# Four dense units of a graph layer's edges: built in both layers instead of gathered in the second

### Which function is being tuned?

```python
def _graph_conv(x, W, edge_src, edge_dst, edge_weight, n_nodes):
    support = x @ W
    msg = support[edge_src] * edge_weight[:, None]
    return jax.ops.segment_sum(msg, edge_dst, num_segments=n_nodes)
...
h = _graph_conv(features, W1, edge_src, edge_dst, edge_weight, n)
out = _graph_conv(h, W2, edge_src, edge_dst, edge_weight, n)
...
xn = _layernorm(x, axis=-1)
x = x + _L0_gnn_ref(xn, edge_weight, W1, W2, src, dst) + _L0_mix_ref(xn[None], ...)[0]
x = x + _L0_ffn_ref(_layernorm(x, axis=-1)[None], ...)[0]
```

### What was edited?

The kernel has 29 dense units, NX, instead of 25. The four new ones are the last 120 of the gathered chunks: layer 1 still gathers them (34 gathered units, 204 steps, as before), and layer 2 gathers 29 units (174 steps). Layer 2's program begins with four units that are built as in layer 1 and applied at once to `h1`, with no slab stored or loaded, and with 0, 7, 8 and 9 gather steps beside them; then come the 25 loaded units with 6 steps each (before: none beside the first and 8 or 9 beside each other). The end of layer 1 (last placements, leftover rows, `s_acc`) now stands within the first of the four builds. The accumulator of layer 2, `t0s`, is cleared by GpSimd instead of VectorE. The ring has four step buffers until the last of the four builds is done, then six. Tables of the dense chunks grow from 750 to 870 columns.

```diff
+NB = 4
+NX = NU + NB
+GU2 = GU - NB * KB // UG
+STEPS2 = GU2 * QK
...
+        BSTEPS = (0, 7, 8, 9)
+        FIRST2 = [sum(BSTEPS[:j]) for j in range(NB)] + [sum(BSTEPS) + (STEPS2 - sum(BSTEPS)) * j // NU for j in range(NU + 1)]
...
+        def steps_of(d):
+
+            return (STEPS * d // NU, STEPS * (d + 1) // NU) if d < NU else tuple(FIRST2[d - NU:d - NU + 2])
...
+        def unit_of(d):
+
+            return NB + d if d < NU else d - NU
...
+        ring, used, held = [[], []], [0] * RING2, [None] * RING2
+        for layer, n in enumerate((STEPS, STEPS2)):
+            for s in range(n):
+                b = s % RING if layer == 0 or s < sum(BSTEPS) else (s - sum(BSTEPS)) % RING2
+                ring[layer].append((b, used[b], held[b]))
+                used[b] += 1
+                held[b] = STEPS * layer + s
...
@@ sync
-            sp.wait_ge(s_bmm, NU * KB + CREDIT)
+            sp.wait_ge(s_acc, 1)
+            for c in range(NC):
+                sp.dma_start(block_rows(h1_d, c), block_sb(t1s, c)).then_inc(s_h1, 16)
+            for i in range(NU, NX - TABS):
+                sp.wait_ge(s_bev, i * KB + KB)
+                turn_tables(i + TABS)
+
+            sp.wait_ge(s_bmm, NX * KB + CREDIT)
...
@@ gpsimd
-                b, _, size = ring_of(s, layer)
-                if s >= size:
-                    pool.wait_ge(s_hu, STEPS * layer + s - size + 1)
+                b, _, before = ring[layer][s]
+                if before is not None:
+                    pool.wait_ge(s_hu, before + 1)
+                elif layer:
+                    pool.wait_ge(s_bmm, NX * KB + CREDIT)
...
             all_rows(0, xn_d)
+            pool.wait_ge(s_ap, CT * NU)
+            pool.memset(t0s[:], 0.0).then_inc(s_t0z, 1)
             pool.wait_ge(s_h1, 16 * NC)
 
-            for s in range(STEPS):
+            for s in range(STEPS2):
                 gathers(s, 1, h1_d)
...
@@ tensor
-            for i in range(NU):
+            for d in range(NX):
                 for m in range(KB):
-                    build_chunk(i, m)
-                    if m == dense_at[0][i]:
-                        place_dense(i - 1, 0)
-                    all_gathered(steps_at(i, "m", m, 0), 0)
+                    build_chunk(d, m)
+                    if d == NU and m == ends_at:
+                        place_gathered(GU - 1, 0)
+                    if m == dense_at[d]:
+                        place_dense(d - 1)
+                        if d == NU:
+                            first, n_rows = first_row(pe)
+                            steps = total(pe)
+                            all_rows(0, first, n_rows, steps)
+                    all_gathered(steps_at(d, "m", m), layer_of(d))
+                if d == NU:
+                    pe.wait_ge(s_acc, 1)
                 for p in range(CT):
-                    apply(i, p, t0s, 0)
-                    all_gathered(steps_at(i, "p", p, 0), 0)
-            first, n_rows = first_row(pe)
-            steps = total(pe)
-            place_gathered(GU - 1, 0)
-            place_dense(NU - 1, 0)
-            all_rows(0, first, n_rows, steps)
+                    apply(d, p, t1s if layer_of(d) else t0s)
+                    all_gathered(steps_at(d, "p", p), layer_of(d))
```

More of the change, by code:

```diff
@@ L57 @@
 DC = NU * KB
+CB = C0 - NB * KB
+DX = NX * KB
 NCH = C0 + DC + 2
@@ L79 @@
 assert KV * KVT + 1 == T and KVT == NU - 1
+assert GU2 * UG == CB and DX == NB * KB + DC and NX % 2 == 1
 assert KB % 2 == 0 and EARLY_LO <= LR and EARLY_MV <= MR and QK % HK == 0 and FG * P <= HB * HK * P
@@ L144, in gps_layer @@
         h1_d = dram("h1_d", [NP, D])
-        tab_d = dram("tab_d", [P, 2 * DC])
-        off_d = dram("off_d", [1, DC], I32)
+        tab_d = dram("tab_d", [P, 2 * DX])
+        off_d = dram("off_d", [1, DX], I32)
         slab_d = dram("slab_d", [NU * P, T * P])
@@ L167, in gps_layer @@
         flo = sb("flo", [1, 2], I32)
-        t0_i = sb("t0_i", [P, GU + NU], I32)
-        drow = sb("drow", [P, 2, GU + NU])
+        t0_i = sb("t0_i", [P, GU + NX], I32)
+        drow = sb("drow", [P, 2, GU + NX])
         hots = sb("hots", [P, HB * HK * P])
@@ L197, in gps_layer @@
         dkr = sb("dkr", [P, GU * QT])
-        dk0 = sb("dk0", [P, GU + NU])
+        dk0 = sb("dk0", [P, GU + NX])
         reg = sb("reg", [P, 6])
@@ L211, in gps_layer @@
         iotaw = build[:, LR * P + MR * WT:]
[L213 to L216, removed]
+        SCRATCH = NCH + 4 * DX
+        tab = t1s[:, NCH + DX:NCH + 3 * DX]
+        lo, nkey = tab[:, 0:DX], tab[:, DX:2 * DX]
+        off = t1s[:, NCH + 3 * DX:SCRATCH].bitcast(I32)
         dgr = build[0:MMP, 0:MMC * P].bitcast(I32).rearrange("p (c e) -> p c e", e=P)
@@ L222, in gps_layer @@
         dsti = t1s[:, 0:NCH].bitcast(I32)
-        srcd = t1s[:, NCH:NCH + DC].bitcast(I32)
+        srcd = t1s[:, NCH:NCH + DX].bitcast(I32)
         g0 = T * P
         ext = pa[:, g0:g0 + 2 * NCH].bitcast(I32).rearrange("p (c m) -> p c m", m=2)
[L226 to L229, removed]
+        bp = build[:, 3600:3600 + DX]
+        src_i = build[:, 4480:4480 + DX].bitcast(I32)
+        exc = build[:, 0:DX]
+        dtmp = build[:, 2460:2460 + NX]
         gmx = build[:, 900:900 + GU * QT]
@@ L386, in gps_layer, with layer_of, steps_at @@
         SLOT2 = (("p", 0), ("p", 1), ("p", 2), ("p", 3), ("p", 4), ("p", 5), ("p", 6), ("p", 3), ("p", 6))
[L388 to L393, removed]
+        BSTEPS = (0, 7, 8, 9)
+        FIRST2 = [sum(BSTEPS[:j]) for j in range(NB)] + [sum(BSTEPS) + (STEPS2 - sum(BSTEPS)) * j // NU for j in range(NU + 1)]
+        def layer_of(d):
+            return 0 if d < NU else 1
+        def steps_of(d):
+            return (STEPS * d // NU, STEPS * (d + 1) // NU) if d < NU else tuple(FIRST2[d - NU:d - NU + 2])
+        def steps_at(d, where, n):
+            first, after = steps_of(d)
             assert after - first <= len(SLOT1)
-            slots = sorted((SLOT2 if layer else SLOT1)[:after - first])
+            slots = sorted((SLOT1 if d < NX else SLOT2)[:after - first])
             return [first + k for k, slot in enumerate(slots) if slot == (where, n)]
@@ L402, in gps_layer @@
             for p in range(CT):
-                before = STEPS * i // NU + sum(len(steps_at(i, "m", m, 0)) for m in range(KB))
-                before += sum(len(steps_at(i, "p", q, 0)) for q in range(p))
+                before = STEPS * i // NU + sum(len(steps_at(i, "m", m)) for m in range(KB))
+                before += sum(len(steps_at(i, "p", q)) for q in range(p))
                 if made < STEPS // HK and HK * (made - HB) + HK <= before:
@@ L408, in gps_layer, with free_for_dense @@
         assert made == STEPS // HK
[L410 to L418, removed]
+        def unit_of(d):
[7 more added lines that the diff above has]
+                held[b] = STEPS * layer + s
+        def free_for_dense(d, where, last, behind):
             for at in range(last[0], last[1]):
-                so_far = STEPS * i // NU if not layer else STEPS * max(i - 1, 0) // (NU - 1)
+                so_far = steps_of(d)[0]
                 near = []
                 for n in range(KB if where == "m" else CT):
-                    for s in steps_at(i, where, n, layer):
+                    for s in steps_at(d, where, n):
                         if n < at:
@@ L431, in free_for_dense @@
             assert False
-        dense_at = [[None] + [free_for_dense(i, layer, "mp"[layer], ((5, 24), (1, 6))[layer], (4, 1)[layer])
-                              for i in range(1, NU)] for layer in range(2)]
+        dense_at = [None] + [free_for_dense(d, "mp"[d >= NX], ((5, 24), (1, 6))[d >= NX], (4, 1)[d >= NX])
+                             for d in range(1, NX + NU)]
+        ends_at = 2
         def build_banks(i):
@@ L442, in build_banks @@
             for m in range(KB):
-                if i > 0 and m == dense_at[0][i] + 1:
+                if i > 0 and m == dense_at[i] + 1:
                     banks.append((7, 4)[i % 2])
@@ L449, in build_banks @@
             return use, wait
-        build_at = [build_banks(i) for i in range(NU)]
+        build_at = [build_banks(i) for i in range(NX)]
         def chunk_at(m):
@@ L595, in _ @@
                 sp.wait_ge(s_slab[p], 16 * NU)
-                sp.wait_ge(s_ap, CT * (NU - 1) + p + 1)
+                sp.wait_ge(s_ap, CT * (NX - 1) + p + 1)
                 slab_load(0, p)
-            sp.wait_ge(s_acc, 1)
-            for c in range(NC):
-                sp.dma_start(block_rows(h1_d, c), block_sb(t1s, c)).then_inc(s_h1, 16)
             for i in range(NU):
                 for p in range(CT):
-                    sp.wait_ge(s_ap, i * CT + CT * NU + p + 1)
+                    sp.wait_ge(s_ap, i * CT + CT * NX + p + 1)
                     if i < NU - 1:
@@ L610, in _ @@
                         xn_load(u + 2, u % 2)
-            sp.wait_ge(s_ap, 2 * CT * NU)
+            sp.wait_ge(s_ap, CT * (NX + NU))
             def x_load(u):
@@ L745, in all_rows @@
```

(139 more changed lines are left out.)

22 lines of the change are left out of this document (9 added, 13 removed).

### What does the profiler show before the change?

How to read it: one execution, slowest core, us unless ns; L and a number is a source line. 1 busy time by engine, 2 the same in 40 slices (tenths; PEclk the granted TensorE clock), 3 DMA queues, 4 the chain that set the end, 5 groups by cost and what they waited for, 6 DMA issues and landing times. The chain is left out here.

```text
span 3139.8 us, 47974 instructions
## 1 busy us (share of the span) xinstructions
PE 2688.8 (86%) x14412; PEld 1985.4 (63%) x14413; DVE 1375.2 (44%) x3748; ACT 1361.7 (43%) x2953; POOL 1909.9 (61%) x2005
## 2 busy tenths in 40 slices
PE   0999999999999999898888888888977748999950
PEld 0576666666676676665565565555656738889940
DVE  7656656556555655432222223222216751111138
ACT  4887888888888885000000000000004523434422
POOL 1766666666666666377777777777762672222236
PEclk6999999999999999999999899998989979999975
DMA  7455455455455455766566666656542454454365
GB/s 237 140 175 173 135 177 174 136 174 174 139 168 178 140 168 184 247 194 184 181 187 185 187 183 181 184 181 187 182 131 73 134 181 134 154 153 147 115 192 165
DMA packets 268416, 527.05 MB, mean 168 GB/s; under 512 B 58823, under 2 KB 155086, under 8 KB 268096
## 3 DMA queue, kind: packets, MB, share of 16 engines
q0 software_dynamic: 88848, 240.99, 25.5%
q1 hardware_dynamic: 155312, 259.08, 25.3%
q10 hardware_dynamic: 24064, 24.62, 2.5%
HBM read 394.15 MB, written 131.79 MB: 168 GB/s over the span
## 5 line engine op out<-in xcount | busy, mean ns | idle before, releaser
L731 POOL DMA_INDIRECT pa<-xn_d,srcs x816 | 785.4, 963 | 385.6 <-issue 212.1
L731 POOL DMA_INDIRECT pa<-h_d,srcs x544 | 526.5, 968 | 195.7 <-issue 162.1
L1031 PE MATMUL bank<-t1s,pa 128*128 128x256 f32 x2450 | 612.5, 406 | 0.7 <-DVE scr L1283 0.7
L1031 PE MATMUL bank<-t0s,pa 128*128 128x256 f32 x2450 | 556.0, 383 | 7.3 <-DVE pa L1436 7.1
L1031 PEld LDWEIGHTS bank<-t1s,pa 128*128 128x128 f32 x2450 | 492.1, 206 | 104.3 <-issue 33.1
L1031 PEld LDWEIGHTS bank<-t0s,pa 128*128 128x128 f32 x2450 | 459.4, 190 | 103.4 <-issue 42.8
L1019 PE MATMUL bank<-build 128*128 128x343 f32 x1500 | 467.0, 459 | 63.3 <-DVE build L1418 61.0
L1436 DVE TENSOR_TENSOR pa<-bank,pa 128x343 f32 x750 | 372.1, 511 | 270.2 <-ACT pa L842 126.0
L837 ACT ACTIVATE build<-build,ones 128x343 f32<-128x343 f32 x750 | 436.4, 582 | 24.4
L835 ACT ACTIVATE build<-build,tabs 128x343 f32<-128x343 f32 x750 | 425.1, 567 | 33.0 <-issue 27.4
L1019 PEld LDWEIGHTS bank<-build 128*128 128x128 f32 x1500 | 277.2, 190 | 229.7 <-issue 95.4
(11 more groups left out here) (259 smaller groups left out, 2594.6 us busy)
## 6 DMA issues: line engine op xcount, KB each, us to landing
slab_d<-pa SPq DMA_DIRECT2D x175, 448.0 KB, 5.6
pa<-slab_d SPq DMA_DIRECT2D x175, 448.0 KB, 3.6
pa<-in_w ACTq DMA_DIRECT2D x32, 512.0 KB
pa<-in_w SPq DMA_DIRECT2D x32, 512.0 KB, 3.7
pa<-ys_d SPq DMA_DIRECT2D x109, 130.0 KB
pa<-xn_d,srcs POOLq DMA_INDIRECT x816
pa<-eo_d SPq DMA_DIRECT2D x49, 256.0 KB, 4.3
pa<-h_d,srcs POOLq DMA_INDIRECT x544
```

What stands on the lines that cost most here:

```text
L731: pool.indirect_dma_start(gath2[b * QT + j], None, table, bass.IndirectOffsetOnAxis(ap=srcs[:, n:n + 1], axis=0)).then_inc(s_g[b], 16)
L1031: ins = pe.matmul(app[i % 2][:, 0:D], slab3[:, s, :], table[:, s * D:(s + 1) * D], start=s == 0, stop=s == T - 1)
```

### What were the times without the change?

| | before |
|---|---|
| time, median of 3 | 3136.27 us |
| span of the profiled execution | 3139.8 us |
| TensorE (PE) busy | 2688.8 us, 86% |
| GpSimd (POOL) busy | 1909.9 us, 61% |
| VectorE (DVE) / ScalarE (ACT) busy | 1375.2 / 1361.7 us |
| last dense applies of layer 1 in | 1265 to 1270 us |
| dense applies of layer 2 | from within 1280 to 1290 us, none after 2340 us |
| TensorE waits for gathered rows, 1230 to 2330 us | 91.5 us (ring in `pa`), 40.5 us (ring in `build`) |

### What happened to the run time?

Faster: a run takes 2.2% less time than it did.

The changed kernel took 3067.06 us (median of 4 runs, 3064.41 to 3068.99), against 3137.8 us for the kernel before beside it: a ratio of 0.9777, 95% interval 0.9766 to 0.9789. The profiled executions have spans of 3139.8 us before and 3067.0 us after, 72.8 us apart.

The account below looks back on a forecast made before the run. Gathers on GpSimd bound layer 2 before, TensorE after: loaded units start near 1470 us, 25 x 31.8 = 795 us ends the layer near 2265, some 75 us earlier, less 3 us for tables: 3066 us, 8 times in 10 between 3038 and 3103.

Parts of the forecast that it names:

- The prediction's sum: Layer 2 with the change: 25 loaded units start near 1470 us, take 31.8 us each, and end the layer near 2265.
- The clock: TensorE in layer 2's loaded units: full clock assumed, so an apply costs 22.2 us where it cost 24.5.
- The start of the loaded units: Layer 2 after its four builds: near 1266 + 174 + 16 + 14 = 1470 us.
- The turn between the layers: Between layers 1 and 2: about 14 us stay, because the last rows and the sum h1 are still waited for.
- The waits in the builds: Four units built in layer 2: 2.5 us of waits for each, beside a build of 18.7 us.
- The loaded units: The 25 units of layer 2 whose slabs are loaded: 31.8 us each, 795 us in all.
- TensorE's own work: A loaded unit of layer 2: 36.7 us less 2.2 us, times 22.2 / 24.5, that is 31.3 us.
- jitter: Loaded units of layer 2: allowance that takes the unit from 31.3 us of TensorE to 31.8 us.
- some 75: End of layer 2: near 2265 us where the applies ran to about 2340, some 75 us earlier.
- The 3 us for longer tables at the start: Start of the kernel: longer tables cost 3 us.
- The way to a slower kernel: Layer 2: gather waits stay, clock held at 0.92, about 36 us a unit, kernel about 3168 us; chance of slower 0.06.
- The stages behind: After layer 2: these stages only shift in time.

### Why was the prediction right, and where its terms were off?

The forecast was 3066 us, between 3038 and 3103; 3067.06 us were measured.

**The main cause.** Before the change, layer 2 was limited by the pace at which GpSimd issues gathers, one each 1.27 us. With 120 gathers left out of the kernel before and nothing else changed, the layer ended 151.1 us earlier, 1.26 us a gather; the prediction charged GpSimd 1.27 us a gather, 152 us in all. The DMA engines were not full at that pace (their share was 0.61, and 0.69 in the changed kernel). The four units that take their place are about 165 us of TensorE work, and they come nearly free only as long as the gathers are the limit: added on top of all 816 gathers they moved the end of layer 2 by 29.5 us. Both together gave 72.8 us and not 151.1 - 29.5 = 121.6 us, since without the 120 gathers TensorE becomes the limit (300.00 us busy in 300) and its added work no longer fits into waits. The prediction's sum stands on this turn of limits: it took 30.5 us of GpSimd and 31.3 us of TensorE for a unit whose slab is loaded, and let TensorE set the time.

**The clock.** The prediction took the full clock for the loaded units, because layer 1, where it took TensorE to be never idle (it is busy 398.21 of 400 us there), had 1.00. It came: 1.00 for 0.92, and an apply of 22.5 us for 24.5. But the clock was not what the kernel before paid for. 107 us of repeated TensorE work in its layer 2 raised the clock to 0.97 and left the time where it was (ratio 0.9994, interval 0.9984 to 1.0003). In the changed kernel TensorE is the limit, and there the 2.0 us less for each apply are part of the sum. The Trainium skill ("TensorE: Matmul & The Clock Gate", section "What's actually happening") says that the throttled clock is the default and that activity releases it; the trace agrees, with 0.92 at 259.67 us busy in 300 and 1.00 at 300.00.

**The start of the loaded units.** Predicted near 1470 us, and measured at 1469.0. Two terms in it were off and cancelled, and that is luck. The turn between the layers was put at 14 us; it took 21.6 us of TensorE (a wait of 15.8, 3.8 for the leftover row's matmuls, 2.0 for two placements), because clearing the accumulator on GpSimd held up a VectorE instruction on the path: with the clearing on ScalarE the wait of 15.8 us was 6.8. The waits in the builds were put at 2.5 us a unit, 10 us in all; they were 65.7 - 63.3 = 2.4 us in all four.

**The loaded units.** Predicted 31.8 us each; they took (2274.4 - 1469.0) / 25 = 32.2 us, 10 us more over 25 units, with no waits for gathers. The undersized term was TensorE's own work, put at 31.3 us (the other 0.5 us were for jitter): the prediction scaled all of it by the ratio of the apply at either clock, 22.2 / 24.5, but in layer 2 after, the apply itself costs 22.5 us, and of the rest the projection hardly shrank (a matmul of it went from 614 to 606 ns, one of an apply from 405 to 382).

**The end of the layer.** Not in the prediction at all: before, the last gathers trailed behind the last apply, with a wait of 6.1 us, and 25.5 us passed from the last apply's end (2336.9 us) to the next stage. After, 15.2 us pass. The row of that wait before:

```profile
2344.14 1.08 PE L1045 MATMUL sums<-build,hots 128*32 128x256 f32 x8 [6.13 <-DMA build<-h_d,srcs]
```

These 10 us cancel the 10 us above. The applies alone ended 62.5 us earlier (2274.4 for 2336.9 us), where the prediction had some 75. The 3 us for longer tables at the start did not show: the first apply of layer 1 starts 1.6 us later (110.2 for 108.6 us), but layer 1 ends at the same time.

**The way to a slower kernel**, 36 us a unit because waits for gathers stay and hold the clock down, did not come. That the number of gathers no longer matters is shown directly: with 150 fewer of them in the changed kernel, the loaded units took the same time, and the 7.8 us by which that run was shorter lie behind layer 2.

**The stages behind.** The prediction let them only shift, and the two traces have 777.4 us each. The kernel before with repeated TensorE work in layer 2, which changes nothing behind it, had 765.5 us there, so equal lengths are luck too.

So the mechanism held and the total came out within 1.1 us, but that closeness is luck: terms of 8 and 10 us missed in both directions, and the stages behind layer 2 alone vary by more.

### What carries over to other kernels?

Find the pace of the engine that ends the waits (here 1.27 us a gather), and count what a change takes from it; then work out where the next engine becomes the limit, since work that was free below that point costs in full beyond it. Test it by leaving out the suspected limit alone and by adding the new work alone: 151.1 us gained and 29.5 us lost did not add up to the 72.8 us of both, and the gap is the change of limit. A low TensorE clock beside waits may be worth nothing until they are gone: here 107 us of added work raised it, and the time stayed.

### What did the runs show of the hardware that was not expected?

A memset on GpSimd of 128 x 12544 floats (1275.96 to 1286.51 us) stopped a VectorE instruction on 128 x 4 elements that began 1.3 us into it: it ended at 1286.53 us, 0.02 us behind the memset, 9.23 us for what took 0.23 us in the kernel before. With the clearing on ScalarE (10.66 us, about as long) beside the same instruction it took 0.23 us again, and the kernel 3056.8 us (ratio 0.9744 for 0.9777). The Trainium skill ("SBUF — State Buffer", section "Who interferes with whom") says that VectorE and GpSimd share a pair of ports as an exclusive lock, that `tensor_scalar` is among the instructions that can take it when their operands meet certain conditions, and that whichever issues first holds it for its whole instruction; the trace agrees, with the 9.23 us that end with the memset. In the two runs with fewer or more gathers in the changed kernel, where the memset is still on GpSimd, the same instruction took 9.27 and 9.37 us. So a small VectorE instruction on the path can cost the rest of a long one on GpSimd.

Also, the time behind layer 2 is no constant. Runs that leave out rows or count edges twice route the tokens otherwise (107 expert tiles for 109) and took 764 to 769 us there, where the kernels before and after took 777.4; but a run with all 109 tiles took 765.5 us, and why is open. Runs of this kernel are better compared by the start of the stage behind the change than by their total.
